# One-core attention and int8 linear: attention output laid out for the projection through DRAM instead of TensorE transposes

### What does this kernel compute?

```python
# x: 8 x 1024 x 256; 16 query heads of 16 dims, 4 key/value heads
xn = x * rsqrt(mean(x * x) + EPS) * norm_w
q, k, v = heads(xn @ w_q), heads(xn @ w_k), heads(xn @ w_v)
q = q * rf; k = k * rf
scores = einsum('brknd,bkmd->brknm', q5, k) / scale   # causal
p = softmax(scores)
s = einsum('brknm,bkmd->brknd', p, v)
x = layernorm(x + (x + s @ w_o))
x_scale = max(abs(x).max() / 127, EPS)                 # over all batches
acc = clip(round(x / x_scale), -128, 127) @ weight_int8.T
x = layernorm(x + (acc * x_scale * weight_scale.T + bias))
```

### What does the change do?

The `out` and `sT` jobs are gone. An output chunk is stored to DRAM, the sums of eight heads are fetched over 128 partitions, inverted, stored, and fetched again broadcast beside the outputs, and GpSimd multiplies the two in the projection's layout. The ring of four PSUM banks becomes three for the maxima and one for jobs alone. The four query loads are issued one by one, in other places. The last batch's last chunk is still transposed on TensorE, and its four projections all come after the loop, where two were within it.

```diff
-assert UNIT_STEPS * NKV % RING == 0
-JRING = 4
+assert NMB % RING == 0 and UNIT_STEPS * NKV % RING == 0
 SLOTS = NKV
 PV_SLOT = 1
-OUT_HEAD, JOB_HEAD, SIDE_HEAD = 2, 0, 2
+READ_HEAD, JOB_HEAD, SIDE_HEAD = 2, 0, 2
...
-OUT_STEPS = 2, 6
-ST_STEPS = 3, 5, 9, 11
-WO_STEPS = 4, 7, 10, 12
+WO_STEPS = 4, 6, 12, 14
...
+SUMSQ_STEP = 1
+RMS_STEP = 5
+SCALE_STEPS = [9, 11, 14, 16]
+INVERT_STEPS = [22, 34, 45, 5]
+JOIN_STEPS = [31, 40, 1, 10]
...
-LAST_STEPS = 43, 44, 45, 46
-LAST_JOBS = ("sT", 0), ("wo", 0), ("sT", 1), ("wo", 1)
...
-        o_sb = sb("o_sb", [P, CHUNK])
-        denom_inv = sb("denom_inv", [P, 4, NKV])
-        s_sb = sb("s_sb", [P, TILES, DM])
-        sT = sb("sT", [P, HALVES, 2 * P])
+        o_sb = sb("o_sb", [P, 2, CHUNK])
+        denoms = sb("denoms", [P, 8 * CHUNK // P])
+        denom_inv = sb("denom_inv", [P, CHUNK])
+        sT = sb("sT", [P, HALVES, SEQ])
...
+        half_inv = rest[0:64, 0:CHUNK]
+        last_s = rest[:, CHUNK:SEQ].rearrange("p (t n) -> p t n", t=4)
...
-        ps_m = ctx.enter_context(nc.psum_tensor("ps_m", [P, JRING, CHUNK], F32))
+        ps_m = ctx.enter_context(nc.psum_tensor("ps_m", [P, RING, CHUNK], F32))
         ps_o = ctx.enter_context(nc.psum_tensor("ps_o", [P, CHUNK], F32))
+        ps_j = ctx.enter_context(nc.psum_tensor("ps_j", [P, CHUNK], F32))
...
+        inverses = nc.dram_tensor("inverses", [8, CHUNK], F32).ap()
+        outputs = nc.dram_tensor("outputs", [2, UNITS, P, SEQ], F32).ap()
...
-            def load_q(half, b):
-                for j, heads in enumerate((slice(0, NKV), slice(NKV, 8))):
-                    load_stack(qst[half], 1 + half, heads, Q_ORDER, b, q_in[2 * half + j])
+            def load_q(u, b):
+                half, j = divmod(u, 2)
+                load_stack(qst[half], 1 + half, slice(NKV * j, NKV * (j + 1)), Q_ORDER, b, q_in[u])
+            def store_output(i, b):
+                u, c = divmod(i, 2)
+                sp.wait_ge(o_read, b * 8 + i + 1)
+                sp.dma_start(outputs[b % 2, u, :, c * CHUNK:(c + 1) * CHUNK], o_sb[:, i % 2]).then_inc(o_stored[i % 2], 16)
+            def heads_of(k, b):
+                h, c = divmod(k, 2)
+                return outputs[b % 2, 2 * h:2 * h + 2, :, c * CHUNK:(c + 1) * CHUNK].rearrange("u (j d) n -> (u j) d n", d=VW)
+            def fetch_denoms(k, b):
+                h, c = divmod(k, 2)
+                sp.wait_ge(o_stored[c], b * 64 + 32 * h + 32)
+                if b or k:
+                    sp.wait_ge(inverse_out, 16 * (b * 4 + k))
+                sp.dma_start(denoms[:, :], heads_of(k, b)[:, DH].rearrange("a (g w) -> a g w", g=16)).then_inc(denoms_in, 16)
+            def store_inverse(k, b):
+                sp.wait_ge(inverted, b * 4 + k + 1)
+                if b or k:
+                    sp.wait_ge(s_in, 32 * (b * 4 + k))
+                sp.dma_start(inverses.rearrange("a (g w) -> (a g) w", g=16), denoms[:, :]).then_inc(inverse_out, 16)
+            def fetch_outputs(k, b):
+                h, c = divmod(k, 2)
+                cols = slice(c * CHUNK, (c + 1) * CHUNK)
+                sp.wait_ge(o_stored[c], b * 64 + 32 * h + 32)
+                if b:
+                    sp.wait_ge(full["wo"], b * 4 - 2 + 2 * c)
+                if b or k:
+                    sp.wait_ge(joined, b * 4 + k)
+                sp.dma_start(sT[:, h, cols], heads_of(k, b)[:, 0:DH]).then_inc(s_in, 16)
+                sp.wait_ge(inverse_out, 16 * (b * 4 + k) + 16)
+                sp.dma_start(denom_inv[:, :], inverses.unsqueeze(1).broadcast_to([8, DH, CHUNK])).then_inc(s_in, 16)
+            def fetch_half(b):
+                sp.wait_ge(o_stored[1], b * 64 + 48)
+                sp.wait_ge(full["wo"], b * 4)
+                heads = heads_of(3, b)[0:NKV]
+                sp.dma_start(sT[0:64, 1, CHUNK:SEQ], heads[:, 0:DH]).then_inc(half_in, 16)
+                sp.dma_start(half_inv, heads[:, DH:DH + 1].broadcast_to([NKV, DH, CHUNK])).then_inc(half_in, 16)
             def load_max(u, b):
@@ -473,24 +495,52 @@
                 if not first:
                     wait_apart(sp, pv_done, b * STEPS)
-                load_q(1, b)
+                load_q(2, b)
+                if not first:
+                    store_output(7, b - 1)
+                load_q(3, b)
+                if not first:
+                    fetch_denoms(3, b - 1)
+                if first:
+                    load_x(range(2, NB // 2), x_in)
+                store_output(0, b)
+                if not first:
+                    store_inverse(3, b - 1)
+                    fetch_outputs(3, b - 1)
                 load_max(1, b)
                 if first:
-                    load_x(range(2, NB // 2), x_in)
+                    load_x(range(NB // 2, NB), x_in)
+                store_output(1, b)
+                store_output(2, b)
+                fetch_denoms(0, b)
                 load_max(2, b)
-                if first:
-                    load_x(range(NB // 2, NB), x_in)
+                store_inverse(0, b)
                 if not last:
                     store_parts(0, b + 1)
+                store_output(3, b)
+                if not last:
                     load_k(b + 1, 1 - par)
                     store_parts(1, b + 1)
                     wait_apart(sp, pv_done, b * STEPS + 2 * UNIT_STEPS)
                     load_q(0, b + 1)
+                fetch_outputs(0, b)
+                store_output(4, b)
+                fetch_denoms(1, b)
                 load_max(3, b)
+                store_inverse(1, b)
+                fetch_outputs(1, b)
                 if not last:
                     store_parts(2, b + 1)
+                    load_q(1, b + 1)
+                store_output(5, b)
+                if last:
+                    fetch_half(b)
+                store_output(6, b)
+                fetch_denoms(2, b)
+                if not last:
                     load_max(0, b + 1)
+                store_inverse(2, b)
+                fetch_outputs(2, b)
...
-                    wait_read(pe, "sT", i, b)
+                    pe.wait_ge(joined, b * 4 + 3 + i // 2)
                     for t in range(2):
+                        at = (2 * i + t) * P
                         for h in range(HALVES):
-                            last = pe.matmul(bank_[:, t * DM:(t + 1) * DM], (xnT[:, h, i * 2 * P:] if tail else sT[:, h])[:, t * P:(t + 1) * P],
+                            last = pe.matmul(bank_[:, t * DM:(t + 1) * DM], sT[:, h, at:at + P],
                                              w_o_sb[:, h], start=h == 0, stop=h == HALVES - 1)
...
-                ring = ring_bank("bank", b, i)
-                wait_place("bank", b, i)
+                g = i % RING
+                if i >= RING or not (isinstance(b, int) and b == 0):
+                    pe.wait_ge(bank_read, b * UNITS * NMB + i - RING + 1)
                 for n, j in enumerate(heads):
-                    last = pe.matmul(ring[:, n * length:(n + 1) * length],
+                    last = pe.matmul(ps_m[:, g, n * length:(n + 1) * length],
                                      qst[u // 2][0:KROWS, NKV * (u % 2) + j, qt * P:(qt + 1) * P],
...
+            pe.wait_ge(o_read, NB * 8)
+            for t in range(4):
+                last = pe.transpose(banks_a[0][:, t * P:(t + 1) * P], o_sb[:, 1, t * P:(t + 1) * P], ident[:, :])
+            last.then_inc(last_full, 1)
+            for i in (0, 1):
+                job("wo", i, b, 1, None, banks_b[i])
+            pe.wait_ge(last_normal, 1)
+            for t in range(4):
+                last = pe.transpose(banks_a[1][:, t * P:(t + 1) * P], last_s[:, t], ident[:, :])
+            last.then_inc(last_full, 1)
+            pe.wait_ge(last_read, 1)
             for i in (2, 3):
-                job("sT", i, b, 1, None, banks_a[i])
-            for i in (2, 3):
-                job("wo", i, b, 1, None, banks_b[i - 2], True)
+                job("wo", i, b, 1, None, banks_b[i])
...
+                n = b * 4 + i // 2
+                if n:
+                    act.wait_ge(o_stored[c], 16 * n)
+                act.activation(o_sb[:, i % 2], ps_o[:, :], ACT.Copy).then_inc(o_read, 1)

...
+            act.wait_ge(last_full, 2)
+            act.activation(sT[64:128, 1, CHUNK:SEQ], banks_a[1][64:128], ACT.Copy).then_inc(last_read, 1)
...
-                elif kind == "out":
-                    u, c = divmod(i, 2)
-                    o = bank_.rearrange("p (t j w) -> p t j w", t=4, w=VW)
-                    if b or i:
-                        dve.wait_ge(free["out"], b * 8 + i)
-                    dve.reciprocal(denom_inv[:, :, :], o[:, :, :, DH]).then_inc(denom, 1)
-                    dve.wait_ge(denom, b * 8 + i + 1)
-                    dst = s_sb[:, 4 * c:4 * c + 4, 4 * DH * u:4 * DH * (u + 1)].rearrange("p t (j d) -> p t j d", d=DH)
-                    dve.tensor_tensor(dst, o[:, :, :, 0:DH], denom_inv[:, :, :].unsqueeze(3).broadcast_to([P, 4, NKV, DH]),
```

(162 more changed lines are left out.)

### Where does the old version spend its time?

One profiled execution on the slowest core, in us unless ns is written; L12 is line 12 of the kernel. 1 busy time (PEld: TensorE's weight loads), 2 busy tenths in 40 slices (PEclk: granted clock), 3 DMA queues, 4 the chain that ended last, 5 costly groups with the idle time before them and its releaser, 6 DMA issues.

```text
span 1240.2 us, 23615 instructions
## 1 busy us (share of the span) xinstructions
PE 1141.1 (92%) x7461; PEld 499.8 (40%) x7461; DVE 1011.2 (82%) x3194; ACT 912.5 (74%) x2134; POOL 420.2 (34%) x631
## 2 busy tenths in 40 slices
PE   4499999999999999999999999999999999987664
PEld 2123433444345434543354334543454335334442
DVE  5688779888988888888888888888888888952898
ACT  3137767788777877687778777777868776876797
POOL 2013432235223521433223522252244321223586
PEclk9669989999999999999999999999999999999676
DMA  3832460305130333006020613033300611000123
GB/s 100 170 53 70 149 130 6 48 2 100 43 53 2 65 79 53 2 11 132 19 36 2 110 33 53 2 73 70 53 2 22 122 31 25 2 2 1 35 103 135
DMA packets 45818, 68.23 MB, mean 55 GB/s; under 512 B 10240, under 2 KB 27392, under 8 KB 45696
## 3 DMA queue, kind: packets, MB, share of 16 engines
q1 hardware_dynamic: 45696, 66.74, 25.6%
HBM read 41.81 MB, written 24.12 MB: 53 GB/s over the span
## 4 chain that ended last, share of the span: by engine, by line
PE 77%; POOL 6%; issue 5%; DVE 5%; ACT 4%; DMA 2%; SPq 1%; ACTq 0%; POOLq 0%; DVEq 0%
PE ps_o L622 22%; PE ps_t L604 19%; PE ps_m L590 19%; PE ps_m L575 4%; PE ps_m L547 4%; POOL qkv L1245 3%; PE ps_m L542 2%; PE ps_m L562 2%; ACT prob L792 2%; DVE masked L976 1%; PE ps_m L536 1%; POOL z_rstd L1195 1%; DVE maxes L980 1%; PE ps_m L569 1%; DMA qst<-max_rows 1%
## 5 line engine op out<-in xcount | busy, mean ns | idle before, releaser
L792 ACT ACTIVATE prob<-ps_t 128x512 f32<-128x512 f32 (+3 forms) x1536 | 685.2, 496 | 240.1 <-PE ps_t L604 236.4
L976 DVE CUSTOM_DVE_ANT_0 masked<-ps_m,causal 128x128 bf16<-128x128 f32 (+3 forms) x1024 | 445.9, 486 | 75.2 <-PE ps_m L590 70.0
L604 PE MATMUL ps_t<-qst,kst 99*128 99x512 bf16 (+3 forms) x1536 | 479.4, 330 | 5.6 <-DMA qst<-max_rows 3.7
L590 PE MATMUL ps_m<-kst,qst 96*128 96x512 bf16 (+3 forms) x1536 | 449.3, 336 | 21.9 <-DMA qst<-scratch 15.6
L980 DVE TENSOR_REDUCE maxes<-ps_m 128x1 f32<-128x512 f32 x512 | 331.0, 685 | 50.9 <-PE ps_m L590 47.0
L1210 POOL TENSOR_SCALAR_AFFINE_SELECT prob<-prob 128x512 f32<-128x512 f32 x256 | 162.6, 635 | 576.5 <-ACT prob L792 576.5
L622 PE MATMUL ps_o<-prob,vst 128*32 128x512 f32 (+3 forms) x3072 | 329.3, 501 | 4.2 <-ACT o_sb L801 2.7
L590 PEld LDWEIGHTS ps_m<-kst,qst 96*128 96x128 bf16 x1536 | 140.8, 99 | 276.6 <-issue 88.4
L604 PEld LDWEIGHTS ps_t<-qst,kst 99*128 99x128 bf16 x1536 | 147.7, 98 | 186.4 <-ACT prob L792 109.3
L622 PEld LDWEIGHTS ps_o<-prob,vst 128*32 128x32 f32 x3072 | 61.7, 108 | 129.0 <-issue 87.3
L976 DVE DVE_READ_ACCUMULATOR2_ANT maxes<- 128x1 f32 x1024 | 84.6, 83 | 0.0
(11 more groups left out here) (117 smaller groups left out, 888.6 us busy)
## 6 DMA issues: line engine op xcount, KB each, us to landing
qst<-scratch SPq DMA_DIRECT2D x192, 128.0 KB, 5.3
scratch<-parts SPq DMA_DIRECT2D x15, 768.0 KB, 6.0
rows<-in_L_attn_x_dram SPq DMA_DIRECT2D x8, 1024.0 KB, 8.5
kst<-scratch SPq DMA_DIRECT2D x48, 128.0 KB, 4.2
out_dram<-prob SPq DMA_DIRECT2D x8, 512.0 KB, 2.9
scratch<-parts SPq DMA_DIRECT2D x10, 384.0 KB, 3.9
out_dram<-s_sb SPq DMA_DIRECT2D x4, 512.0 KB, 2.9
out_dram<-resid SPq DMA_DIRECT2D x4, 512.0 KB, 2.9
```

What stands on the lines that cost most here:

```text
L590: last = pe.matmul(ring[:, n * length:(n + 1) * length], qst[u // 2][0:KROWS, NKV * (u % 2) + j, qt * P:(qt + 1) * P], kst[par][0:KROWS, j ...
L604: pe.matmul(ps_t[:, i % RING, q0:CHUNK], kst[par][:, head, kt * P:(kt + 1) * P], qst[u // 2][:, NKV * (u % 2) + head, c * CHUNK + q0:(c + ...
L792: act.activation(prob[:, n % 3, head, q0:CHUNK], ps_t[:, i % RING, q0:CHUNK], ACT.Exp, scale=DH ** -0.5).then_inc(exped, 1)
L976: last = dve.tensor_tensor_reduce(masked[:, i % 2, m * length:(m + 1) * length], view[:, m, :], causal[:, CHUNK - length:CHUNK], 1.0, NEG, ...
```

### How fast was the old version?

| what | value |
|---|---|
| median of 3 executions | 1239.49 us (1237.39 to 1241.19) |
| profiled execution's own time, and its span | 1242.46 us, 1240.2 us |
| PE busy | 1141.1 us, 92% |
| DVE busy | 1011.2 us, 82% |
| ACT busy | 912.5 us, 74% |
| POOL busy | 420.2 us, 34% |
| DMA, mean | 55 GB/s |
| share of the chain of waits on PE | 77% |

### What did the forecast say?

TensorE, busy 134.4 of 136 us, was taken to set the pace in the eight batches. The sum was 1239.5 - 42 (jobs removed) + 16 (ring waits) + 4 (after the loop) = 1217 us, range 1199 to 1242 us.

### Faster or slower?

The edit cost 2.0% of the run time.

| what | before | after |
|---|---|---|
| median, 6 executions each | 1241.4 us | 1267.7 us |
| span of the profiled execution | 1240.2 us | 1258.1 us |
| PE busy | 1141.1 us | 1115.8 us |
| DVE busy | 1011.2 us | 985.5 us |
| POOL busy | 420.2 us | 456.6 us |

The changed kernel takes 1.020 times as long as the one before (95% interval 1.0169 to 1.0231), 26 us more by the medians. Its six executions go from 1259.9 to 1273.7 us, so that the profiled one, 1259.9 us, is the fastest of them. TensorE is busy 25 us less, and the kernel is slower nevertheless: TensorE stands idle more, and some of its work runs at a lower clock. The first view is the waits of TensorE in the changed kernel (engine, line, what ended the wait, us in total, times, longest).

A forecast was written before the change was run, and what follows sets the result against it.

The forecast's parts named there:

- nothing of the way through DRAM has to lie on the path: In the batches: a joined chunk is wanted several steps later, a step being 2.8 us, so the DRAM way costs nothing.
- GpSimd's low load: In a whole batch: GpSimd, busy 46 of 136 us, has room for four multiplications.
- the ring of three banks in lockstep with VectorE: Slower case, most steps: 0.15 us in each of 384, 58 us, about 1259 us with the tail; chance of slower 0.13.
- My term of 16 us: Three banks for maxima: 0.3 us wait in every sixth to seventh step or so, 2 us a batch, 16 us in all.
- a store or fetch that holds back the loads of the maxima in SyncE's queue: In the one in-order queue: it would add to the slower case; no size given, chance of slower 0.13.
- The saving of TensorE's work: In the eight batches: twelve transpose jobs fewer, 0.44 us each, give 5.3 us a batch, about 42 us in all.
- full clock in a whole batch: In the stretch of a whole batch: TensorE is busy 134.4 of 136 us at full clock.
- the forecast of 4 us more: After the loop: two more projections of eight matmuls, 0.24 us each, with their VectorE work, cost about 4 us.

### Why was the prediction wrong?

The forecast was 1217 us, and the kernel took 1267.7 us against 1241.4 us before. The main cause is one wait that repeats in each of the first seven of eight batches. GpSimd, which takes its work in order, came at step 31 to the first multiplication of outputs by inverse sums, whose operand was fetched late, and stood about 7 us; behind it in its program was the splitting of the row maxima of step 32, for which TensorE then stood about 5 us, and its granted clock was low for some 7 us after. With this one multiplication moved behind the splitting, to step 35, and all else as changed, the kernel took 1220.5 us, 47 us less. With the fetch issued sooner instead, GpSimd's stand was gone too, and the kernel took 1241.3 us. The traces give nearly the same for the move. From the transposition of maxima at step 20 to that at step 32 a batch is 4.8 us shorter without the wait, and from 32 to 44 it is 2.0 us shorter, while the part from 44 to the next 8 is 0.8 us longer. That is 6.1 us a batch or 43 us in seven, and the spans of the two profiled executions differ by 41.5 us; the changed kernel's was the fastest of its six.

Point by point:

- The step of the prediction that failed was "nothing of the way through DRAM has to lie on the path: a joined chunk is wanted several steps later". The consumer of the chunk did have time. But the multiplication sits in the program of an engine that also serves the path, and an operand that is late there delays all that follows. I asked when the result was wanted and not when the operand would be there, nor what came behind it. GpSimd's low load (46 of 136 us busy) said nothing on that. The diff showed the order in SyncE's program: the fetch stood behind a query load that waits for a store of the same step.
- The slower case that I named was first the ring of three banks in lockstep with VectorE, 58 us. It costs 4.4 us in the kernel before (1245.9 us with this part of the change alone) and nothing measurable with the way through DRAM (1220.5 us with three banks and one, 1220.7 us with one ring of four). My term of 16 us for it was several times too high. I gave one sentence to a store or fetch that holds back the loads of the maxima in SyncE's queue. What happened is near to it, but the hold was on GpSimd, ahead of the maxima themselves.
- The saving of TensorE's work was put at 5.3 us a batch, 0.44 us a job. Where nothing else binds it came in full: from step 8 to 20, with four jobs fewer, the batch is 1.6 to 1.7 us shorter for the 1.76 us forecast. Elsewhere less came. With the wait removed a batch takes 131.1 us for 133.4 before, 2.3 us less and not 5.3 us. Most of what is missing is in the part from 44 to the next 8. There TensorE is busy 30.4 us for 31.6 before, mean of six batches, but the part takes 32.3 us for 31.9. So the work did leave, and TensorE stands 1.8 us for 0.3 in its place. One reason shows: in four of these batches GpSimd stands 1.4 to 2.6 us ahead of the third multiplication of outputs by inverse sums, and TensorE then waits 0.6 to 1.75 us, in three of the four for the causal masks behind that multiplication. The step that failed is thus at work here as well. What else binds was not settled. The chain of waits of that kernel has 11% in DMA for 2% before, with the store of the query parts and the load of queries in it, but with one ring of four it has 4% and the time is the same.
- That this kernel of 1220.5 us comes near the forecast of 1217 us is partly luck. The batches were to give 42 us and gave about 19 (eight times 2.3 us), and the ring was to take back 16 us and took nothing. Some 4 us more came from a disturbance in the first batch of the kernel before, a wait of 2.7 us with 0.51 of full clock over the next 7 us. It makes 41.8 us of the way from step 20 to step 32, for 37.6 us in the kernel with the multiplication moved.
- The low clock was not in my sum at all. TensorE had full clock in a whole batch before (1.00), and I took that as given. After each of the seven waits it was not: 2.0 us of the 6.8 us that a wait costs in the two parts beside it fall in the part behind it.
- The time after the loop came out near the forecast of 4 us more: from the last transposition of maxima to the end are 139.0 us where before they were 136.7 us, with five jobs of transposes fewer in the same stretch, 2.2 us at 0.44 us each. So the other work there takes 4.5 us more.
- That 34 MB more of DMA traffic made the kernel slower than before is refuted: the kernel of 1220.5 us moves the same 102 MB. Whether the traffic takes a part of the saving was not tried. Its place in time matters all the same. With the two fetches issued sooner the kernel took 1241.3 us and not 1220, since TensorE then waited for the next batch's queries.

The Trainium skill, page "TensorE: Matmul & The Clock Gate", section "Architectural detail: the array is 16× 32×32, not 1× 128×128", gives GpSimd's queue as strictly first in, first out on each of its processors. The trace agrees: the splitting, with its operand ready at 580.1 us, started at 585.4 us, behind the multiplication. The same page, section "HAM oscillation — how this bites in real kernels", describes a loop in which TensorE waits for data in every turn and so begins each turn at half clock. This case agrees: in each of the seven batches the wait is followed by a stretch partly at half clock, with a mean granted clock between 0.60 and 0.76 over 7 us.

### What carries over to other kernels?

When work is moved to an idle engine, ask of each instruction when its last operand lands, and what stands behind it in that engine's program: an engine with a load of a third can hold the whole kernel. Put an instruction that waits for a DMA behind those that the critical engine waits for, not ahead of them. A stand of a few us of TensorE is to be priced with the slow clock behind it, here 6.8 us for a wait of about 5 us, and a load without slack is a reason not to put other transfers ahead of it.

### What did the runs show of the hardware?

The granted clock fell after shorter disturbances than I expected. In the kernel with the fetches issued sooner a wait of 2.0 us, in 7 us in which TensorE was busy 5.0 us, already came with 0.77 in those 7 us. In the kernel before with three banks and one, waits of 0.9 and 1.7 us, 8 us apart, were followed by 0.50 over 7 us, so that 30 matmuls were done where stretches of 7 us at full clock have 54 to 60. Not every such wait did this. In the kernel of 1220.5 us waits of 1.8 us, at 300 and at 477 us of its trace, left the granted clock at 1.00 in the 7 us around and behind them. What decides between the two was not tried. From the issue of the store of query parts to the issue of the load behind it were 8.4 us with the two fetches ahead of the store, and 5.8 us with them behind.
